# A recurrent layer moved from a stage of its own into the attention stage before it

**Trace summary.** How to read it: one execution, slowest core, us unless ns; L and a number is a source line. 1 busy time by engine, 2 the same in 40 slices (tenths; PEclk the granted TensorE clock), 3 DMA queues, 4 the chain that set the end, 5 groups by cost and what they waited for, 6 DMA issues and landing times. The chain is left out here.

```text
span 1257.3 us, 26689 instructions
## 1 busy us (share of the span) xinstructions
PE 969.7 (77%) x8033; PEld 732.9 (58%) x8064; DVE 760.8 (61%) x1885; ACT 704.3 (56%) x2726; POOL 359.8 (29%) x803
## 2 busy tenths in 40 slices
PE   3999999985400038999995999999999868787673
PEld 2777777764200036777774777777777534444373
DVE  3554544554886676443434777777777557878635
ACT  3766666664300031111115999999999557777543
POOL 2222223330700005000000144534445435555400
PEclk9999999998755557999997999999999878989987
DMA  6400000001322201000000000000000000000000
GB/s 206 127 2 0 0 0 0 0 2 33 48 54 35 67 22 46 1 1 0 0 0 1 2 3 0 0 0 0 0 0 2 1 1 1 0 0 0 1 1 34
DMA packets 23416, 21.64 MB, mean 17 GB/s; under 512 B 4992, under 2 KB 21408, under 8 KB 22592
## 3 DMA queue, kind: packets, MB, share of 16 engines
q1 hardware_dynamic: 21600, 19.13, 6.3%
q10 hardware_dynamic: 1760, 1.84, 0.5%
HBM read 16.74 MB, written 4.22 MB: 17 GB/s over the span
## 5 line engine op out<-in xcount | busy, mean ns | idle before, releaser
L409 ACT ACTIVATE plain_prob<-plain_psc,plain_negmax 128x128 f32<-128x128 f32 x512 | 183.5, 397 | 0.0
L409 ACT ACTIVATION_READ_ACCUMULATOR plain_prob<-plain_psc,plain_negmax 128x1 f32 x512 | 122.2, 239 | 0.0
L1278 ACT ACTIVATE moe_act<-moe_a 128x512 f32<-128x512 f32 x48 | 28.7, 597 | 139.1 <-PE moe_g L1219 139.1
L409 ACT ACTIVATE rope_prob<-rope_psc,rope_negmax 128x128 f32<-128x128 f32 x256 | 91.8, 398 | 5.5 <-DVE rope_negmax L447 5.5
L447 DVE TENSOR_REDUCE plain_negmax<-plain_psc 128x4 f32<-128x512 f32 x128 | 87.7, 686 | 11.3 <-PE plain_psc L265 11.0
L439 DVE TENSOR_TENSOR plain_prob<-plain_prob,plain_share 128x512 f32<-128x512 f32 x128 | 91.3, 713 | 4.4
L409 ACT ACTIVATE causal_prob<-causal_psc,causal_negmax 128x128 f32<-128x128 f32 x256 | 91.1, 386 | 1.6 <-DVE causal_negmax L447 1.6
L421 ACT ACTIVATE plain_probT<-plain_ppt 128x512 f32<-128x512 f32 x128 | 78.6, 614 | 18.7 <-PE plain_ppt L349 18.3
L349 PE MATMUL plain_ppt<-const_f_sb,plain_prob 128*128 128x128 f32 x512 | 84.8, 289 | 0.2
L421 ACT ACTIVATE causal_probT<-causal_ppt 128x512 f32<-128x512 f32 x64 | 38.9, 607 | 64.5 <-PE causal_ppt L349 64.5
L265 PE MATMUL plain_psc<-plain_kT,plain_qT 32*128 32x128 f32 x1024 | 74.2, 283 | 0.0
(11 more groups left out here) (352 smaller groups left out, 2537.1 us busy)
## 6 DMA issues: line engine op xcount, KB each, us to landing
w_L_ffn_c_fc<-in_L_ffn_c_fc_dram SPq DMA_DIRECT2D x1, 1536.0 KB, 10.6
w_L_attn_w_qkv<-in_L_attn_w_qkv_dram SPq DMA_DIRECT2D x1, 1536.0 KB, 6.4
x_all<-in_x_dram SPq DMA_DIRECT2D x4, 256.0 KB, 7.4
w_L_attn_w_qkv<-in_L_attn_w_qkv_dram SPq DMA_DIRECT2D x1, 1024.0 KB, 10.7
ctx_all<-in_ctx_dram SPq DMA_DIRECT2D x1, 1024.0 KB, 5.0
ctxT_all<-in_ctx_T_dram SPq DMA_DIRECT2D x1, 1024.0 KB, 6.9
dist_dram<-dtw_a SPq DMA_DIRECT2D x8, 128.0 KB, 2.5
out_dram<-x_all SPq DMA_DIRECT2D x1, 1024.0 KB, 3.9
```

The lines of the kernel that those rows point to most:

```text
L409: ins = act.activation(prob[ge % 2][:, n * P:(n + 1) * P], psc[ge % 4][:, n * P:(n + 1) * P], ACT.Exp, bias=negmax[:, ge % 4, n:n + 1], ac ...
L1278: act.activation(act_a[u][:, :], up[u][0][:, :], ACT.Silu)\
```

**Starting point.**

| what | before |
|---|---|
| median of three executions | 1264.84 us |
| the profiled execution, its time | 1259.12 us |
| its span | 1257.3 us |
| PE (TensorE matmul) busy | 969.7 us, 77% |
| DVE (VectorE) busy | 760.8 us, 61% |
| ACT (ScalarE) busy | 704.3 us, 56% |
| POOL (GpSimd) busy | 359.8 us, 29% |

**Computes.**

```python
def _L1_xattn_ref(query, key, value, Wq, bq, Wk, bk, Wv, bv, Wo, bo):
    ...
    q = (query @ Wq.T + bq).reshape(B, Sq, NHEAD, HEAD_DIM)
    ...
    q = q * cos + _rotate_half(q) * sin
    k = k * cos + _rotate_half(k) * sin
    scores = jnp.einsum('bqhd,bkhd->bhqk', q * scale, k)
    attn = jax.nn.softmax(scores, axis=-1)
    out = jnp.einsum('bhqk,bkhd->bqhd', attn, v).reshape(B, Sq, D_MODEL)
    return out @ Wo.T + bo

def _L1_ffn_ref(x, wf, uf, bf, wi, ui, bi, wc, uc, bc, wo, uo, bo, in_c):
    c0 = jnp.broadcast_to(in_c, (batch, in_c.shape[0]))
    def step(c, xt):
        ft = jax.nn.sigmoid(xt @ wf.T + c @ uf.T + bf)
        it = jax.nn.sigmoid(xt @ wi.T + c @ ui.T + bi)
        gt = jnp.tanh(xt @ wc.T + c @ uc.T + bc)
        c = ft * c + it * gt
        return (c, None)
    c_final, _ = lax.scan(step, c0, x)
    return jnp.tanh(jnp.einsum('tbi,oi->tbo', x, wo) + c_final @ uo.T + bo)

x = _layernorm(x + _L1_xattn_ref(x, ctx_1024, ctx_1024, ...))
x = _layernorm(x + _L1_ffn_ref(x, ...))
```

**Change tried.** The steps of the recurrence become items of the rope stage's loop, two batches behind the attention. `rt` (slot 1) turns the finished batch, of which GpSimd keeps a copy `rin`; `r` (slot 2) does its seven products into one bank: the output product of the batch in the last quarter, and the three gates in the others. ScalarE then does three tanh in slot 2, VectorE the sums in slot 3. The sigmoid is written as a tanh, with the state kept doubled; the weights `uf`, `ui`, `uc`, `uo` and two biases are halved once, in an earlier stage. q is projected and rotated in slot 0 instead of slot 1. The loop gets one more body behind the last batch. Only the tail is left as a stage: the product of the last state, the sums, the tanh and the layer norm.

```diff
-    last_post = 2 if kind == "plain" else 1
+    last_post = 1 if kind == "causal" else 2
...
-        ITEMS = [("q0", 1, 1), ("y", 2, -1), ("xt", 3, 2)]
+        ITEMS = [("q0", 0, 1), ("rt", 1, -2), ("y", 2, -1), ("r", 2, -2), ("xt", 3, 2)]
...
-    ON_VECTOR = {"causal": ("y", "xt"), "plain": ("y",), "rope": ("y", "q0")}[kind]
+    ON_VECTOR = {"causal": ("y", "xt"), "plain": ("y",), "rope": ("y", "q0", "r")}[kind]
...
+                    elif k == "rt":
+                        wait(pe, rin_ready, b + 1)
+                        mm = pe.transpose(m[:, 0:P], rin[p][:, :], consts["ident"])
+                    elif k == "r":
+
+                        wait(pe, moved["rt"], b + 1)
+                        pe.matmul(m[:, 3 * P:4 * P], rT[p][:, :], recurrent["wo"], start=True, stop=True)
+                        wait(pe, moved[k], b + 1)
+                        for n in range(3):
+                            pe.matmul(m[:, n * P:(n + 1) * P], recurrent["w"][n], rT[p][:, :],
+                                      start=True, stop=False)
+                            mm = pe.matmul(m[:, n * P:(n + 1) * P], recurrent["u"][n], c_state[p][:, :],
+                                           start=False, stop=True)
...
+                if k == "r":
+
+                    wait(eng, moved[k], b + 1)
+                    for n in range(3):
+                        ins = eng.activation(gates[:, n, :], m[:, n * P:(n + 1) * P], ACT.Tanh,
+                                             bias=recurrent["bias"][n], scale=0.5 if n < 2 else 1.0)
+                    ins.then_inc(gates_ready, 1)
+                    return
...
+                if rope:
+                    dve.tensor_scalar(c_state[0][:, :], recurrent["c0"].broadcast_to([P, P]), 2.0, None, ALU.mult)\
+                       .then_inc(moved["r"], 1)
...
-                            if (y_end if k == "y" else slot) != g or not exists(b + off) or k not in ON_VECTOR:
+                            if (y_end if k == "y" else slot + (k == "r")) != g or not exists(b + off) \
+                                    or k not in ON_VECTOR:
...
+                            elif k == "r":
+
+                                wait(dve, gates_ready, bi + 1)
+                                dve.tensor_tensor(recurrent["pre"][:, bass.ds(bi * D, D)], m[:, 3 * P:4 * P],
+                                                  recurrent["bo"], op=ALU.add).then_inc(pre_ready, 1)
+                                wait(dve, moved[k], bi + 1)
+                                dve.scalar_tensor_tensor(parts[:, 0, :], gates[:, 0, :], 1.0, c_state[pi][:, :],
+                                                         ALU.add, ALU.mult).then_inc(parted, 1)
+                                dve.scalar_tensor_tensor(parts[:, 1, :], gates[:, 1, :], 1.0, gates[:, 2, :],
+                                                         ALU.add, ALU.mult).then_inc(parted, 1)
+                                wait_alone(dve, pre_ready, bi + 1, dve_spare)
+                                wait_alone(dve, parted, 2 * bi + 2, dve_spare)
+                                dve.scalar_tensor_tensor(c_state[1 - pi][:, :], parts[:, 0, :], 0.5,
+                                                         parts[:, 1, :], ALU.mult, ALU.add)\
+                                   .then_inc(moved[k], 1)
...
+                        if rope:
+                            pool.tensor_copy(rin[q][:, :], x_all[:, bass.ds((b - 1) * D, D)])\
+                                .then_inc(rin_ready, 1)
...
+        for name in ("L1_ffn_uf", "L1_ffn_ui", "L1_ffn_uc", "L1_ffn_uo"):
+            act.activation(self.weights[name][:, :], self.weights[name][:, :], ACT.Copy, scale=0.5)\
+               .then_inc(self.led, 1)
+        for name in ("L1_ffn_bf", "L1_ffn_bi"):
+            act.activation(self.weights[name], self.weights[name], ACT.Copy, scale=0.5).then_inc(self.led, 1)
...
-def recurrent_stage(nc, consts, weights, x_all, xT):
+def recurrent_tail(nc, consts, weights, x_all, c_state, pre):
...
+                pe.matmul(bank[:, 0:D], c_state[:, :], weights["L1_ffn_uo"][:, :], start=True,
+                          stop=True).then_inc(common_made, 1)
...
+                act.wait_ge(common_made, 1)
+                act.activation(common[:, :], bank[:, 0:D], ACT.Copy).then_inc(common_moved, 1)
...
+                    act.wait_ge(summed, c + 1)
+                    act.activation(parts(z, c), parts(z, c), ACT.Tanh).then_inc(tanh_ready, 1)
...
+                dve.wait_ge(common_moved, 1)
+                for c in range(5):
+                    if c < 4:
+                        dve.tensor_tensor(parts(z, c), parts(pre, c),
+                                          common[:, :].rearrange("p (o d) -> p o d", o=1).broadcast_to([P, 4, D]),
+                                          op=ALU.add).then_inc(summed, 1)
+                    if c > 0:
+                        dve.wait_ge(tanh_ready, c)
+                        dve.tensor_tensor(parts(z, c - 1), parts(z, c - 1), parts(x_all, c - 1), op=ALU.add)\
+                           .then_inc(z_ready, 1)
...
-        if "F" in stages:
-            with nc.sbuf_tensor("rnn_xT", [P, NB * P], FP32) as xT:
-                turn_all(nc, "rnn", consts, x_all, xT)
-                recurrent_stage(nc, consts, weights, x_all, xT)
+                             "wo": weights["L1_xattn_Wo"][:, :], "bout": weights["L1_xattn_bo"]},
+                            recurrent={"c_state": c_state, "pre": pre,
+                                       "c0": weights["L1_ffn_in_c"], "bo": weights["L1_ffn_bo"],
+                                       "wo": weights["L1_ffn_wo"][:, :],
+                                       "w": [weights["L1_ffn_" + n][:, :] for n in ("wf", "wi", "wc")],
+                                       "u": [weights["L1_ffn_" + n][:, :] for n in ("uf", "ui", "uc")],
+                                       "bias": [weights["L1_ffn_" + n] for n in ("bf", "bi", "bc")]})
+            recurrent_tail(nc, consts, weights, x_all, c_state[0], pre)
```

More of the change, by code:

```diff
@@ L86, in linker, with attention_stage @@
     return link
-def attention_stage(nc, kind, x_all, xin_all, consts, weights, meanwhile=None):
+def attention_stage(nc, kind, x_all, xin_all, consts, weights, meanwhile=None, recurrent=None):
     rope = kind == "rope"
@@ L152, in attention_stage @@
             kT = pair("kT", [P, 4, P])
+            rT = pair("rT", [P, P])
+            rin = pair("rin", [P, D])
+            gates = sb("gates", [P, 3, P])
+            parts = sb("parts", [P, 2, P])
+            c_state = recurrent["c_state"]
         else:
@@ L203, in attention_stage @@
         done = sem("done")
+        gates_ready, parted = sem("gates_ready"), sem("parted")
+        pre_ready, rin_ready = sem("pre_ready"), sem("rin_ready")
         pool_step = sem("pool_step")
@@ L219, in bank_free @@
                 if at % 2 == n % 2 and exists(bb + off):
-                    wait(eng, moved[k], bb + off + 1)
+                    wait(eng, moved[k], bb + off + (2 if k == "r" else 1))
                     return
@@ L385, in move_item @@
                         ins = copy(xT[p][:, :], m[:, 0:P])
+                elif k == "rt":
+                    ins = copy(rT[p][:, :], m[:, 0:P])
                 elif k[0] == "q":
@@ L414, in body @@
                         for n, (k, slot, off) in enumerate(ITEMS):
-                            if slot == g and exists(b + off) and k not in ON_VECTOR:
+                            if slot == g and exists(b + off) and (k not in ON_VECTOR or k == "r"):
                                 move_item(act, k, b + off, (p + off) % 2, n % 2)
@@ L1436, in gpsimd, with parts @@
                 .then_inc(self.steps, 1)
-def recurrent_stage(nc, consts, weights, x_all, xT):
+def recurrent_tail(nc, consts, weights, x_all, c_state, pre):
     with ExitStack() as ctx:
         sem = ctx.enter_context(stage_semaphores(nc, "rnn"))
[L1444 to L1459, removed]
+        z = ctx.enter_context(nc.sbuf_tensor("rnn_z", [P, NB * D], FP32))
+        common = ctx.enter_context(nc.sbuf_tensor("rnn_common", [P, D], FP32))
+        bank = ctx.enter_context(nc.psum_tensor("rnn_bank", [P, SPAN], FP32))
+        common_made, common_moved = sem("common_made"), sem("common_moved")
+        summed, tanh_ready, z_ready = sem("summed"), sem("tanh"), sem("z")
+        def parts(tile, c):
+            return tile[:, c * SPAN:(c + 1) * SPAN].rearrange("p (b d) -> p b d", b=4)
         with nc.Block() as block:
@@ L1492, in _ @@
             @block.scalar
             def _(act):
[L1494 to L1506, removed]
+                act.wait_ge(common_made, 1)
+                act.activation(common[:, :], bank[:, 0:D], ACT.Copy).then_inc(common_moved, 1)
                 for c in range(4):
-                    act.wait_ge(out_moved, c + 2)
-                    act.activation(hidden[:, c * SPAN:(c + 1) * SPAN], z[:, c * SPAN:(c + 1) * SPAN],
```

(18 more changed lines are left out.)

**After the run.** The edit cost 0.64% of the run time.

The change made the kernel slower: 1272.8 us (median of 12 executions, 1264.38 to 1276.22) against 1264.55 us (12 executions of the kernel before), a ratio of 1.0064 with a 95% interval of 1.0046 to 1.0083, about 8 us. The profiled execution took 1276.22 us, with a span of 1274.4 us. It is the slowest of its 12, and the profiled execution of the kernel before (1259.12 us) was faster than any of its 12 (the fastest took 1261.5 us).

A forecast was written before the change was run, and what follows sets the result against it. No engine is full in the rope stage; a ring of waits sets its period, with a serial stage behind. 35 us saved at the end less 14 x 1.6 = 22 us lost gives 13 us: 1252 us, range 1240 to 1267.

The forecast's parts named there:

- The end of the kernel: Behind the rope stage: turning and serial steps removed, 42 us, and perhaps 1 us of output products; 35 us left after additions.
- 8 us for the last step: At the end: the last step's copy, transpose, products, tanh, sums and change of stage stay, an estimated 8 us.
- The period of 12.0 us: Rope stage: one batch's scores to the next's grow from 10.4 us to 12.0 us.
- 1.9 us to the step: Rope loop, slot 2: seven products add 1.6 us, three tanh 0.9 us, some 0.6 us hidden: 1.9 us a batch.
- 0.3 us to the move of q: Rotating q in slot 0 removes a 1.26 us wait but puts about 1.1 us before the normalisation: gain about 0.3 us.
- Its tanh: ScalarE, rope loop: three tanh of 0.3 us, 0.9 us, before copying turned probabilities; some 0.6 us hides behind the turning.
- the wait for q: Rope stage before: a 1.26 us wait for the rotated q between batches, which rotating q in slot 0 would take away.
- 14 x 1.6 = 22 us lost: Rope stage: fourteen periods carry a step beside full work, each losing 1.6 us, 22 us in all.
- TensorE has room: Rope stage: TensorE, six to eight tenths busy in the page's slices, has room at a period of 12.0 us.
- The way to the slower side: VectorE, 1.3 us more work, becomes second serial piece: period 13.1 us, 38 us lost against 35 gained, 1268 us; slower chance 0.15.

**Why the prediction was wrong.**

The prediction was 1252 us, 13 us faster than before; measured were 1272.8 us, 8 us slower.

**The main cause.** The changed kernel was slower because TensorE's granted clock fell in the attention stage, and it fell because q had been moved from slot 1 to slot 0. In the two profiles the stage stood for 87 us at half clock after the change and for 36 us before. (The profile after is of a long execution and the one before of a short one; over a whole execution the half clock differs by 57 us between the two, and by about 30 us between executions of the median clock.) With filler matmuls in TensorE's waits and everything else as changed, the clock was 0.98 over the stage and the kernel took 1248.4 us in place of 1272.8, near the predicted 1252. The same kind of fillers in the kernel before, which had less clock to get back, gained nothing (1271.9 us, a ratio of 1.002). With q put back in slot 1 and the steps kept, the clock was 0.90 over the stage, as before the change, and the kernel took 1253.7 us. With q moved alone, in the kernel before, it took 1304.7 us at a clock of 0.67 over the stage, and with fillers there 1268.4 us.

**The end of the kernel: right.** The prediction took the turning and the 16 serial steps away and said that 35 us less would stand behind the last attention output, after adding 8 us for the last step. From that output to the end it took 63.4 us before and 28.6 after, 34.8 us less.

**The period of 12.0 us: right as a sum, by luck.** The prediction let a batch of the attention loop grow from 10.4 to 12.0 us, and a batch at full clock took 12.00 us. But it had charged 1.9 us to the step and credited 0.3 us to the move of q, and the two errors cancelled. With the steps and q in slot 1, a clean batch (one without half clock) took 11.26 us behind a batch with a dip of the clock, and by estimate 11.75 us at a steady full clock, against 10.38 to 10.56 before: the step costs 0.9 to 1.3 us. Its tanh are hidden behind the turning of the probabilities almost whole (they ended at 1146.17 us, the turning at 1146.20), and part of the added time took the place of the wait for q. The move of q costs 0.3 to 0.7 us where a gain of 0.3 was credited. In its new place the rotation's last sum runs beside a GpSimd product of 1.04 us in most batches and takes 1.1 us there (its median before was 0.57), ahead of the output copy for which TensorE then waits 1.5 us. How much of the cost is this meeting is not settled: in the kernel with fillers, where the sum took 1.09 and 0.29 us in turn, the long one cost a batch 0.2 us.

**"14 x 1.6 = 22 us lost": the step that failed.** The prediction counted 14 batches, each 1.6 us longer, all at the full clock; it put the loss of clock at nothing, without a reason. In the two profiles the stage grew by 48.5 us. With the clock held by fillers it took 195.8 us, 22.0 us more than the 173.8 before. That this is just the predicted loss is luck in part, since the 173.8 us contain half clock of their own; with q in slot 0 and fillers in both, the steps lengthened the stage from 179.7 to 195.8 us, by 16. The other 26 us of the growth are half clock, and in medians of the whole kernel they are 24 us (1272.8 to 1248.4): in the steady part a block of output product and step of 4.3 us in place of 2.7, and at the start 47 us of half clock, where the kernel before had its full clock after some 13 us of the stage. The profile of before did hold a warning that the prediction passed over: most of its batches were 10.4 or 10.6 us, but two stood at 12.5 and 12.4 (from 1055.13 and from 1109.51 us), both with a mean clock of 0.59. The stage was already losing its clock now and then. "TensorE has room" was read as safety; filling that room with idle matmuls is what gave the clock back.

**The way to the slower side** that was named (VectorE becomes a second serial piece, a period of 13.1 us, 1268 us) came near in time, but for another reason. Its seed was there, rotation and output copy together in slot 0; at full clock they made the batch no longer than the predicted 12.0 us.

**What stays open.** Why the clock falls with q in slot 0. It isn't the meeting of the rotation's sum with the GpSimd product: with q moved alone, the kernel with the lowest clock, the sum took 0.29 us in most batches, and the normalisation lost little more by meeting that product than before the move (about 5 us in all against 4). At full clock TensorE waits in slot 1 for 1.53 and 0.30 us with q in slot 0, and for 0.51 us in slot 1 and 0.7 to 0.8 us before the scores with q in slot 1; but the same waits come in batches that keep the clock and in those that lose it (the batch from 1135.82 us had them and its block ran at full clock). The start differs more plainly: both kernels begin at half clock, the one before left it in its second batch, the one after 47 us in, with TensorE busy most of that time. That fillers hold the clock, and at which places they stood, was tried; how few of them would do, and a kernel with steps and a clock that holds without fillers, was not. How the 19 us that q's place costs beside the steps (1272.8 against 1253.7 us) divide between the longer ring (the chain of waits that sets the period of a batch) and the clock is open as well: the ring is 4 to 10 us by the batches without fillers, and nothing is left of it in the kernels with fillers (1248.4 and 1248.1 us).

**What to carry to other kernels.**

When a loop leaves TensorE short waits, look at the granted clock of each batch in the profile before and not at its mean: a few long batches at a lower clock were the sign here that a small move could cost more than all the work it adds (38 us for q moved by one slot, with no work added). Try a change of order and a change of work each by itself, and with cheap fillers in the waits as a probe, in the kernel before too: if the time falls with more work and the granted clock rises, it is the clock. Before moving a VectorE sum of two operands, see what GpSimd does at its new place.

**What the runs showed of the hardware that was not expected.**

- TensorE busy 43.5 of 50 us with matmuls and transposes of 32-bit numbers stayed at half clock for 47 us; with fillers of 512 columns at the start and in the waits it had the full clock within the first batches (0.93 over 52 us).
- Filler matmuls whose results nobody reads took 24 us off a kernel (1272.8 to 1248.4 us), and in one with q in slot 0 and no steps 36 us (1304.7 to 1268.4 us).
- A VectorE sum of 128 x 128 took 0.29 us alone and 1.11 us where a GpSimd product of 128 x 512 had started 0.07 us ahead of it; where the sum started first, by 0.01 us, it took 0.29 us and the product 1.18 in place of 1.04. A VectorE copy out of the accumulators took 0.68 us beside the same product and was not held up. In the kernel with q moved alone the normalisation met that product instead and took 1.56 us in place of 0.69.
